# A mixed Mamba, mixture-of-experts and attention stack on one core: the step sizes dt of the first block made in two batches, first-layer weights centred by one product, biases added by one-hot products

## The chip, the cores and the metric

The kernel runs on one core of a Trainium2 chip, as one launch. The metric is the device time of that core in microseconds. Each sequence of the batch (8 sequences of 512 tokens, 128 features) passes through four blocks, with a layer norm before and after each.

## What is computed

```python
x = x + ln(L0_attn(ln(x)))   # Mamba-like block: in_proj, causal conv of 4 taps, scan over time
x = x + ln(L0_ffn(ln(x)))    # top-2 of 8 experts, h = z @ W1[e].T + b1[e], gated, then Wo
x = x + ln(L1_attn(ln(x)))   # grouped quadratic plus linear attention; Wh, Wqk, ln_w, ln_b
x = x + ln(L1_ffn(ln(x)))    # gated FFN with int8 weights

# inside L0_attn, per token and head (4 heads)
dt = softplus(dt_raw + dt_bias)              # dt_raw: 4 columns of in_proj
dA = exp(-exp(A_log) * dt)
h  = h * dA + (dt * x_conv) * B;  y = h . C  # the scan
x_conv = silu(conv(x_ssm) + conv_b)
```

The scan is done in chunks of 128 tokens: for a chunk one needs dt, and the running sum of -exp(A_log)*dt from the chunk's start ("cum" below). Layer norms are folded into the weights: a weight matrix is centred over its 128 inputs (its column means are taken out), and a norm's bias enters as a constant row.

## The kernel before, in words

Everything is laid out with 128 partitions. Each engine's program is written out by hand in its own order, with semaphores between the engines; nothing is scheduled by a tool. An engine never passes a waiting instruction. ACT is ScalarE, DVE VectorE, POOL GpSimd, PE TensorE.

**The load stage** (`stage0` on each engine) runs once per sequence, while x and the expert weights W1 arrive in pairs. For sequence i: DVE takes mean and variance (L1085, L1092), GpSimd turns variances into reciprocal roots with a power (`scales`, L497 to L508), ACT normalises into Z (L752), PE transposes Z (L1777), ACT copies the result to XT_hi (L732) and DVE keeps the rest as XT_lo (L1128). XT_hi and XT_lo with w_in_hi and w_in_lo give a product in three parts (L1760 to L1762). Beside that, expert i's W1 is centred: PE forms minus its column means (L1843) and the mean of its bias row (L1844), DVE adds them to W1 (L1343, `folded`), ACT copies to w1_hi (L779), DVE keeps the rest (L1331). PE ends a sequence with eight small products for dt_raw (L1852, L1854). Between these PE runs products whose result nobody reads (`keep_busy`, L1767): 2 ahead of each sequence's transposes and 3 ahead of its dt products.

**Between the loads and the scan** ("the middle" below) the kernel makes dt for all sequences at once: [128 x 128] tiles `tails` (`sm`), 128 columns = 32 chunks x 4 heads. DVE adds the bias (L1388, L1389), ACT takes |v| and exp(-|v|) (L799, L801), then DVE evaluates log(1+e) as a polynomial, each step waiting for the one before (L1391 to L1403, six of them at L1398). PE sums dt over each chunk (L1981, L1982), DVE splits the sums into three bf16 parts (L1417 to L1428), PE transposes them (L1986), SP moves them through DRAM into `parts` (L407, L409). Around it stand the first sequence's own steps. PE projects it in six pieces (`projA(0, k)`, each three products): k = 0, 1 give the two halves of x, 2 and 3 are B and C, 4 and 5 are the two halves of z. Half 0 of the convolution is done by DVE from PSUM (L1411, `convA`), half 1 by GpSimd from three products with the taps that ACT makes (L812; L617, `conv2_made`). ACT: tap (L807), tanh of both halves (L832, waits for `conv_made`, `conv2_made`), copies of B and C (L842), tanh of z (L848). DVE: `xcA` (L1451), `gzA` (L1456), `add_biases` (L1436 to L1438). PE: `pairsA` (L1909), and `bias_products` (L1866 to L1869), which fold the third block's norm bias into w4s. PE waits for a bank's reader before it writes the bank again: projA(0, 2) waits for the convolution of DVE, projA(0, 4) for ACT's copy of B.

**The scan** (`stageA`, 8 sequences x 4 chunks) starts with `chunk_in(0, 0)`: PE transposes the chunk's x (L1891), ACT copies B (L855), DVE forms dt*x (L1467), GpSimd weighs it (L605), and PE multiplies (L1942). The other blocks follow. Two splits of later blocks' weights stand on ACT ahead of the first chunk's successors (L900) and on GpSimd after the first sequence (L655).

## Time and profile before

| | us |
|---|---|
| median of 3 runs | 615.86 |
| lowest and highest | 609.64, 627.09 |
| the profiled execution | 621.32 |
| its span, first to last instruction | 619.6 |
| PE busy in the span | 511.1 (82%) |
| DVE busy | 471.3 (76%) |
| POOL busy | 329.7 (53%) |
| ACT busy | 281.6 (45%) |

The sums of busy time say little here, since the change touches only the first 90 us of the span. There the views by stretch and in order of time are to be read: the chain of waits, which names at each moment the instruction on which the end depends, and the instructions of one engine by start time. In a chain row the first number is the start, the second how long the chain stays there. In a timeline row the first number is the start, the second the duration; names are output<-input, then shapes. Durations of matmuls overlap: the distance of two starts is what one costs.

### The profile page before, as it was taken

How to read it: one execution, taken by the hardware profiler on the slowest of the kernel's cores; microseconds unless marked ns; L12 is line 12 of the kernel's file. 1: busy time of each engine (PE TensorE's matmuls, PEld its weight loads, DVE VectorE, ACT ScalarE, POOL GpSimd, SP SyncE). 2: the span in 40 equal slices, each digit the busy share in tenths (PEclk: the TensorE clock that was granted, in tenths of full speed). 3: DMA queues.
4: the chain of work that ended last, by engine and by line, in shares of the span. 5: the costliest groups of instructions: out<-in, count | busy, mean ns of one | idle time of the engine just before them, and what ended most of it. 6: DMA issues, size and time to landing. Idle time of an engine off the chain costs nothing.

```text
span 619.6 us, 10927 instructions
## 1 busy us (share of the span) xinstructions
PE 511.1 (82%) x3094; PEld 416.4 (67%) x3111; DVE 471.3 (76%) x1726; ACT 281.6 (45%) x608; POOL 329.7 (53%) x384
## 2 busy tenths in 40 slices
PE   6997899998888888685779677688998998879991
PEld 2553787786776767564556455577888888768881
DVE  2668679999989898775455446768898987699974
ACT  3663555654534541142334334354544655545540
POOL 6576167636876877455433266537677332233432
PEclk9899799999999996787889797778998999999997
DMA  7500499960000101233347563312122000000111
GB/s 215 180 1 1 132 285 286 285 182 10 18 27 10 35 13 32 85 104 123 127 146 220 179 198 114 111 35 60 44 69 60 10 2 1 1 2 19 34 35 51
DMA packets 74155, 54.87 MB, mean 89 GB/s; under 512 B 5614, under 2 KB 69614, under 8 KB 74095
## 3 DMA queue, kind: packets, MB, share of 16 engines
q1 hardware_dynamic: 68976, 41.58, 22.6%
q0 software_dynamic: 5120, 12.59, 7.0%
q8 instruction: 26, 0.43, 0.3%
q14 instruction: 33, 0.27, 0.1%
HBM read 19.70 MB, written 34.45 MB: 87 GB/s over the span
## 4 chain that ended last, share of the span: by engine, by line
PE 43%; DVE 26%; issue 15%; POOL 9%; ACT 3%; another core or an unknown queue 3%; DVEq 0%; POOLq 0%; ACTq 0%
PE ps L1760 5%; PE ps L1762 5%; PE ps L1761 4%; POOL z_rows L532 3%; PE ps L2126 2%; PE ps L2192 2%; DVE X L1109 2%; DVE rstats_t L1147 2%; DVE ZT_lo L1128 2%; POOL rstds L517 2%; PE ps L2194 2%; PE ps L2146 1%; PE ps L2117 1%; DVE work L1411 1%
## 5 line engine op out<-in xcount | busy, mean ns | idle before, releaser
L545 POOL DMA_INDIRECT shared_buf<-g_rows,back x64 | 64.1, 1002 | 51.0 <-DVE shared_buf L1571 19.0
L532 POOL DMA_INDIRECT z_rows<-Z,dest x64 | 64.8, 1013 | 27.2 <-issue 16.6
L1760 PE MATMUL ps<-w_hi,ZT_hi 128*128 (+1 forms) x110 | 49.9, 454 | 23.1 <-DVE ZT_lo L1554 13.8
L517 POOL TENSOR_TENSOR rstds<-vars_t,mhalf 128x4 f32<-128x4 f32 (+1 forms) x24 | 31.0, 1293 | 56.6 <-DVE vars_t L1096 29.3
L752 ACT ACTIVATE Z<-X,shift,rstds 128x128 f32<-128x128 f32 x128 | 53.3, 483 | 16.8 <-DVE shift L1073 8.0
L918 ACT ACTIVATE half_tanh<-ps 128x256 f32<-128x256 f32 x78 | 29.1, 384 | 68.9 <-PE ps L1762 43.4
L1562 DVE SCALAR_TENSOR_TENSOR slot_g<-half_tanh,ps 128x256 f32<-128x256 f32 x78 | 31.8, 417 | 35.4 <-ACT half_tanh L918 22.5
L522 POOL TENSOR_TENSOR res_rstd<-rvar,mhalf 128x4 f32<-128x4 f32 x24 | 25.2, 1050 | 39.8 <-DVE rvar L1164 39.8
L1760 PEld LDWEIGHTS ps<-w_hi,ZT_hi 128*128 128x128 f32 x110 | 23.4, 213 | 31.2 <-issue 29.5
L1761 PE MATMUL ps<-w_lo,ZT_hi 128*128 (+1 forms) x110 | 43.7, 397 | 0.0
L1762 PE MATMUL ps<-w_hi,ZT_lo 128*128 (+1 forms) x110 | 43.4, 394 | 0.0
L1942 PE MATMUL ps<-dtx,Edec 128*128 128x64 f32 x256 | 35.0, 281 | 1.9 <-DVE tails L1510 1.8
L1942 PEld LDWEIGHTS ps<-dtx,Edec 128*128 128x128 f32 x256 | 32.4, 198 | 2.9 <-issue 2.7
L1085 DVE BATCH_NORM_STATS2 stats_t<-X 128x6 f32<-128x128 f32 x128 | 27.8, 279 | 4.9 <-DMA X<-in_x 4.7
L605 POOL TENSOR_TENSOR wdtx<-dtx,etail_t 128x256 f32<-128x256 f32 x24 | 14.7, 614 | 29.5 <-DVE dtx L1467 24.4
L1147 DVE BATCH_NORM_STATS2 rstats_t<-RES 128x6 f32<-128x128 f32 x128 | 27.7, 279 | 3.3 <-ACT RES L1026 2.7
L1109 DVE SCALAR_TENSOR_TENSOR X<-RES,res_rstd,X 128x128 f32<-128x128 f32 x96 | 28.7, 359 | 0.3
L858 ACT ACTIVATE Edec<-ps 128x512 f32<-128x512 f32 x32 | 19.2, 599 | 21.1 <-PE ps L1900 21.1
L1760 PE MATMUL ps<-XT_hi,w_in_hi 128*128 128x512 f32 x48 | 24.9, 518 | 3.0 <-ACT Bf L842 1.3
L1762 PEld LDWEIGHTS ps<-w_hi,ZT_lo 128*128 128x128 f32 x110 | 23.2, 211 | 4.3
L2126 PE MATMUL ps<-out_weights,slot_zs 128*128 128x128 f32 x128 | 17.5, 294 | 9.9 <-DVE ZT_lo L1128 9.9
L2053 PEld LDWEIGHTS ps<-out_weights,accT 128*128 128x128 f32 x128 | 19.8, 201 | 8.4 <-ACT accT L925 5.9
(311 smaller groups left out, 1612.3 us busy)
## 6 DMA issues: line engine op xcount, KB each, us to landing
z_rows<-zero SPq DMA_DIRECT2D x34, 512.0 KB, 6.7
g_rows<-slot_g SPq DMA_DIRECT2D x38, 256.0 KB
slot_zs<-z_rows SPq DMA_DIRECT2D x78, 64.0 KB
X<-in_x SPq DMA_DIRECT2D x4, 512.0 KB, 6.4
RES<-in_W1T SPq DMA_DIRECT2D x4, 512.0 KB, 5.2
out<-X SPq DMA_DIRECT2D x8, 256.0 KB, 2.3
z_rows<-Z,dest POOLq DMA_INDIRECT x64
shared_buf<-g_rows,back POOLq DMA_INDIRECT x64
```

What stands on the lines that cost most here:

```text
L517: pool.tensor_tensor(rstds[:, 0:k], vars_t[:, 0:k], mhalf[:, 0:k], ALU.pow).then_inc(zpow_made, 1)
L532: pool.indirect_dma_start(z_rows[group(i)], bass.IndirectOffsetOnAxis(ap=dest[:, i, k, c:c + 1], axis=0), Zr[i % 4][:, c], None).then_inc( ...
L545: pool.indirect_dma_start(got[:, c, k], None, g_rows[group(i)], bass.IndirectOffsetOnAxis(ap=back[:, i, k, c:c + 1], axis=0))\
L752: act.activation(dst[:, c], X[:, i, c], ACT.Identity, bias=shift[:, c:c + 1], scale=rstds[:, k, c:c + 1]).then_inc(z_made, 1)
L1109: ins = dve.scalar_tensor_tensor(X[:, i, c], RES[:, i, c], res_rstd[:, i, c:c + 1], X[:, i, c], ALU.mult, ALU.add)
L1147: dve.bn_stats(rstats_t[:, c], RES[:, i, c]).then_inc(rstats_made, 1)
L1562: dve.scalar_tensor_tensor(slot_g[:, r % 8], half_tanh[:, n % 4], 1.0, bank(H_BANKS[n % 4])[:, 0:HID], ALU.add, ALU.mult).then_inc(g_made, 1)
L1760: pe.matmul(dst, lh, rh, start=start, stop=False)
L1761: pe.matmul(dst, lh, rl, start=False, stop=False)
L1762: return pe.matmul(dst, ll, rh, start=False, stop=stop)
L1942: ins = pe.matmul(bank(6)[:, h * HD:(h + 1) * HD], Mdec[:, c % 2, h], dtx[:, c % 2, h * HD:(h + 1) * HD], start=True, stop=True)
L2126: ins = pe.matmul(bank(5)[:, cols(c)], og[:, half, cols(c)], w_att[:, half], start=half == 0, stop=half == 1)
```

## The change

The dt of sequences 0 to 3 (batch 0) and of 4 to 7 (batch 1) are made apart, in [128 x 64] tiles. Batch 0's polynomial stands on DVE within `stage0` of sequences 4 to 7. Batch 1's stands on GpSimd (`late_dt`, 19 steps, each waiting for the last); DVE gives it the quotient's denominator between the convolution's steps. W1 is centred by one product with the matrix I - 1/128 whose result ACT and DVE read straight from PSUM, and b1 is added by two products with a one-hot [8 x 128] operand; DVE no longer rewrites W1. ACT prepares the one-hots and b1's halves. One filler in place of three stands ahead of a sequence's dt products, and the ten of the middle go. The powers' inputs move from GpSimd to DVE; small weight work moves from DVE to GpSimd and ACT.

```diff
@@ ACT, start @@
             act.activation(expA[:], alog[:], ACT.Exp).then_inc(expA_made, 1)
+            act.wait_ge(consts, 1)
+            for k in range(2):
+                act.activation(one_hot[k], ident[0:EXPERTS, 4 * k:4 * k + 4].unsqueeze(2).to_broadcast([EXPERTS, 4, P]), ACT.Copy)\
+                   .then_inc(bias_made, 1)
+            act.activation(b1_avg, b1r, ACT.Copy, scale=1.0 / P).then_inc(bias_made, 1)
+            act.wait_ge(bias_made, 3)
+            act.activation(b1_hi, b1_avg, ACT.Copy).then_inc(bias_made, 1)
             act.wait_ge(set_v, 1)
             act.activation(w_in_hi[:], w_in[:], ACT.Copy).then_inc(set_a, 1)
...
@@ ACT, after the loads @@
+            cum_exp(0)
+            dt_exp(1)
             def tapA(i, half):
...
@@ ACT, around the first sequence of the scan @@
+            cum_exp(1)
             decayA(0, 0)
-            for n, (h, w) in enumerate(((wff_hi, wff), (w4_hi, w4s))):
-                act.wait_ge(set_v, (7, 9)[n])
-                act.activation(h[:], w[:], ACT.Copy).then_inc(set_a, 1)
+            act.wait_ge(weights_loaded, 16 * NLOADS)
+            act.activation(out_weights[:, 0:4], out_weights[:, 0:4], ACT.Copy, scale=0.5).then_inc(weights_made, 1)
             stageA(0, 0, first=True)
+            act.activation(wffn[:], wffn_i, ACT.Copy).then_inc(weights_made, 1)
+            act.wait_ge(set_v, 6)
+            act.activation(w4_hi[:], w4s[:], ACT.Copy).then_inc(set_a, 1)
+            act.wait_ge(weights_made, 2)
+            act.activation(wff_hi[:], wff, ACT.Copy).then_inc(set_a, 1)
@@ POOL @@
+            power0(7)
...
+            def late_dt():
+                m = sm[1]
+                dt = dt_t[:, SEQS // 2:].rearrange("p s c h -> p (s c h)")
+                pool.wait_ge(step_v, 21)
+                step(pool.tensor_tensor(m[:, 7], m[:, 2], m[:, 6], ALU.mult))
+                step(pool.tensor_tensor(m[:, 5], m[:, 7], m[:, 7], ALU.mult))
+                step(pool.tensor_scalar(m[:, 6], m[:, 5], 1.0 / 15, 1.0 / 13, ALU.mult, ALU.add))
+                for k in (11, 9, 7, 5, 3):
+                    step(pool.tensor_tensor(m[:, 6], m[:, 6], m[:, 5], ALU.mult))
+                    step(pool.tensor_scalar(m[:, 6], m[:, 6], 1.0 / k, None, ALU.add))
...
@@ DVE, batch 0 and the parts of both batches @@
+            def dt_steps(part):
...
+                elif part == 1:
+                    step(dve.tensor_scalar(m[:, 6], m[:, 5], 1.0 / 15, None, ALU.mult))
+                    for k in (13, 11, 9, 7, 5, 3):
+                        step(dve.scalar_tensor_tensor(m[:, 6], m[:, 6], 1.0 / k, m[:, 5], ALU.add, ALU.mult))
...
+            def cum_parts(b):
+                m, cum = sm[b], bank(CUM_BANKS[b])
+                done = 6 * b
+                dve.wait_ge(cum_in_psum, 2 * b + 2)
+                dve.tensor_copy(m[:, 3], cum[:, 0:HALF]).then_inc(cum_copied, 1)
...
@@ DVE, load stage and after @@
-                dve.wait_ge(fold_made, i + 1)
-                dve.tensor_tensor(w1[:, i, :], w1[:, i, :], bank(par), ALU.add).then_inc(folded, 1)
+                if i == 4:
+                    dt_in(0)
+                if i > 4:
+                    dt_steps(i - 5)
+                if i > 0:
+                    w1lo(i - 1)
...
+            w1lo(SEQS - 1)
+            cum_parts(0)
+            dt_in(1)
             convA(0, 1)
+            dve.wait_ge(step_a, 4)
+            step(dve.tensor_scalar(sm[1][:, 5], sm[1][:, 2], 2.0, None, ALU.add))
+            step(dve.reciprocal(sm[1][:, 6], sm[1][:, 5]))
             convA(0, 2)
+            convA(0, 3)
+            parts_rows(0)
...
             xcA(0, 0, 0)
             xcA(0, 0, 1)
-            add_biases()
             gzA(0, 0, 0)
             gzA(0, 0, 1)
+            add_biases()
+            cum_parts(1)
+            parts_rows(1)
             chunk_in(0, 0)
@@ PE, load stage @@
-                pe.matmul(bank(par), negavg, w1[:, i, :], start=True, stop=False)
-                pe.matmul(bank(par), avgrow, b1r[:, i, :], start=False, stop=True).then_inc(fold_made, 1)
-                keep_busy(3, 6)
+                if i > 1:
+                    pe.wait_ge(w1lo_made, i - 1)
+                pe.matmul(bank(i % 2), centre, w1[:, i, :], start=True, stop=False)
+                pe.wait_ge(bias_made, 5)
+                pe.matmul(bank(i % 2), one_hot[i // 4][:, i % 4], b1_hi, start=False, stop=False)
+                pe.matmul(bank(i % 2), one_hot[i // 4][:, i % 4], b1_lo, start=False, stop=True).then_inc(fold_made, 1)
+                keep_busy(1 if i > 0 else 0, 6)
@@ PE, the middle @@
             projA(0, 0)
             projA(0, 1)
-            bias_products()
-            keep_busy(10, 3)
-            pe.wait_ge(step_v, 17)
...
+            dt_cum(0)
+            for k in range(2, 4):
+                projA(0, k)
+            parts_T(0)
+            for k in range(4, 6):
+                projA(0, k)
+            pe.wait_ge(lo_made, SEQS)
+            pairsA(0, 0)
+            bias_products()
+            dt_cum(1)
+            pe.wait_ge(cumexp_made, 6)
+            parts_T(1)
@@ PE, bias_products @@
-                    pe.matmul(dst, avgrow, b4r[:, part], start=False, stop=False)
-                    pe.matmul(dst, negavg, w4s[:, part], start=False, stop=True)
+                    pe.matmul(dst, avgrow, b4r[:, part], start=False, stop=True)
```

**GpSimd, from the last power of the load stage to the first sequence's convolution.** Before (`near` and `before` are columns of w_in):

```order
L592 TENSOR_SCALAR headrows_neg<-headrows 128x512 [waits set_g]
L594 MEMSET w_in 128x128 [waits set_g]
L595 MEMSET w_in 128x128
L598 MEMSET w_in 32x32 [waits fillers]
L598 MEMSET w_in 32x64
L598 MEMSET w_in 32x96
L598 MEMSET w_in 32x128
L617 TENSOR_TENSOR work<-work,taps 128x511 [waits A_taps,A_tap,fillers]
```

Now (Z is batch 1's working tile, fourteen of its nineteen steps are left out):

```order
L607 TENSOR_SCALAR headrows_neg<-headrows 128x512 [waits set_g]
L621 TENSOR_TENSOR Z<-Z 128x64 [waits step_v]
L622 TENSOR_TENSOR Z<-Z 128x64 [waits step_p]
L623 TENSOR_SCALAR Z<-Z 128x64 [waits step_p]
...
L631 TENSOR_TENSOR dt_t<-Z 128x64 [waits step_p]
L632 TENSOR_TENSOR Z<-dt_t,expA 128x64 [waits step_p]
L639 AFFINE_SELECT upto<-upto 128x64 [waits consts,step_p]
L641 AFFINE_SELECT earlier<-onesb 128x128
...
L646 MEMSET w_in 32x128
L665 TENSOR_TENSOR work<-work,taps 128x511 [waits A_taps,A_tap,fillers]
```

The 19 steps stand ahead of the convolution's first instruction, and their first waits for DVE (step_v).

**PE, from the last projection of z to the first chunk of the scan.** Before, the bias products stand ahead of the cumulative sums (L1981), and behind the last projection comes:

```order
L1909 MATMUL ps<-Cf,Bf 128x128 [waits A_M,A_bc,parts_made]
L1909 MATMUL ps<-Cf,Bf 128x128 x3
L1891 MATMUL ps<-ident,work 128x128 [waits A_xc,A_bc,step_a,A_dtx,fillers,rows_moved]
L1891 MATMUL ps<-ident,work 128x128
L1893 MATMUL ps<-ident,Bf 128x128
```

Now:

```order
L2022 MATMUL ps<-Cf0,Bf 128x128 x3
L1975 MATMUL ps<-w4,gz1 128x512 [waits parts_made,weights_loaded,set_v]
L1976 MATMUL ps<-state,squares4 128x512
L1975 MATMUL ps<-w4,gz1 128x128
L1976 MATMUL ps<-state,squares4 128x128
L1977 MATMUL ps<-w4,squares4 128x8
L1932 MATMUL ps<-Z3,squares4 128x64 [waits step_p]
L1933 MATMUL ps<-Z3,squares4 128x64
L1939 MATMUL ps<-identb,Z2 64x128 [waits parts_made,cumexp_made]
L1939 MATMUL ps<-identb,Z2 64x128 x2
L2004 MATMUL ps<-ident,work 128x128 [waits step_v,A_bc,cumexp_made,A_xc,A_dtx,fillers,rows_moved0]
L2004 MATMUL ps<-ident,work 128x128
```

The bias products, and batch 1's sums and transposes, stand between the pairs and the first chunk.

## Rows read from the trace of the kernel before

**Rows 1.** Chain of waits, one sequence of the load stage: start us, us, what

```profile
27.63 0.47 PE ps L1767 x2
28.10 0.44 PE ps L1777 x4
28.53 0.86 PE ps L1843 x2
29.39 1.05 PE ps L1844 x2
30.44 0.75 PE ps L1767 x3
...
31.98 0.47 PE ps L1767 x2
```

**Rows 2.** Chain of waits, the middle

```profile
50.86 0.32 ACT tails L799
...
51.88 0.96 DVE tails L1392
...
53.78 1.25 DVE tails L1398
55.05 1.14 DVE tails L1398
56.21 1.14 DVE tails L1398
57.38 0.30 DVE tails L1398
...
59.59 0.75 DVE work L1411
...
63.95 0.79 PE ps L1760
...
70.71 0.44 DVE dtx L1467
```

**Rows 3.** Busy us (and count) by stretch: PE, PEld, DVE, ACT, POOL, then clock, DMA

```profile
49.20:63.90 14.70, 9.24 (x39) 4.85 (x39) 13.07 (x29) 4.43 (x11) 6.84 (x11) 0.93 0.00 1
63.90:70.70 6.80, 6.69 (x26) 5.39 (x28) 3.63 (x8) 3.82 (x7) 0.00 (x0) 0.65 0.13 33
```

**Rows 4.** Timeline of ACT: start us, duration, line, op, tiles

```profile
10.15 1.63 ACT L752 ACTIVATE Z<-X,shift,rstds 128x128 f32<-128x128 f32 x4
...
51.42 1.43 ACT L807 ACTIVATE work<-ps,columns 128x512 f32<-128x512 f32 x2
...
71.55 0.83 ACT L900 ACTIVATE wff_hi<-wffn 128x768 fp32r<-128x768 f32 x1
...
89.85 0.28 ACT L855 ACTIVATE state<-ps 128x128 f32<-128x128 f32 x1 [0.16 <-PE ps L1893]
```

**Rows 5.** Timeline of PE, first projections and the bias products

```profile
49.28 0.48 PE L1760 MATMUL ps<-XT_hi,w_in_hi 128*128 128x512 f32 x1
...
50.75 1.02 PE L1866 MATMUL ps<-w,gz 128*128 128x512 f32 x2
...
52.75 1.13 PE L1868 MATMUL ps<-w4s,squares 128*128 128x512 f32 x2
...
54.91 2.32 PE L1767 MATMUL ps<-identb 128*128 128x512 bf16 x10
```

**Rows 6.** GpSimd by form, whole span: busy us, mean ns, idle before it

```profile
L605 POOL TENSOR_TENSOR wdtx<-dtx,etail_t 128x256 f32<-128x256 f32 x24 | 14.7, 614 | 29.5 <-DVE dtx L1467 24.4 <-PE ps L1953 4.7
...
L505 POOL TENSOR_TENSOR rstds<-vars_t,mhalf 128x8 f32<-128x8 f32 x8 | 13.3, 1667 | 6.0 <-ACT Z L752 5.8
...
L617 POOL TENSOR_TENSOR work<-work,taps 128x511 f32<-128x511 f32 x8 | 10.2, 1272 | 2.1 <-ACT taps L812 2.1
...
L592 POOL TENSOR_SCALAR headrows_neg<-headrows 128x512 bf16<-128x512 bf16 x1 | 1.8, 1819 | 0.1
L498 POOL TENSOR_SCALAR vars_t<-mv 128x4 f32<-128x4 f32 x8 | 1.8, 226 | 0.6
```

436 lines of the change are left out of this document (239 added, 197 removed).

## The prediction

> **What bounds the kernel now.** The totals decide nothing, because only the first 90 us change. I read the chain of waits of the load stage first. Between 27.63 and 31.98 us it holds nothing but PE: two fillers (0.47), transposes (0.44), the W1 product (0.86), the bias product (1.05), three fillers (0.75), then the eight dt products [rows 1]. So PE bounds this stage, at 4.35 us a sequence, and two of its pieces do no work that is read. Six such periods, counted back from 49.28, are the sequences 2 to 7.
>
> Then the chain of the middle. It leaves PE for DVE: dt's steps run one by one from 50.86, where ACT takes |v|, to 59.59, where the convolution's first instruction finally starts; then the parts, the rest of the convolution, PE's projections from 63.95, and dt times x at 70.71 [rows 2]. By stretch, DVE is busy 13.07 of 14.70 us there, PE 9.24, and the next stretch has PE at 6.69 of 6.80 us with a granted clock of 0.65 [rows 3]. So 49.28 to 70.71, 21.4 us, hangs on DVE's serial chain. GpSimd is free in it: 6.84 us busy, 3.8 of them its half of the convolution, which is ready long before DVE's half. From 70.71 on the scan keeps its own rhythm, so what reaches its first chunk reaches the end.
>
> **The load stage.** ACT now makes four [8 x 512] copies ahead of w_in_hi, and so ahead of the first normalisation, which starts at 10.15 today [rows 4]. Two 512-column taps take 1.43, so 0.7 each [rows 4]; I take 0.6 for a copy, 2.4 us later. Today the first two sequences idle PE; I take this lag as made up by the third sequence (bounds: 1 us earlier to 1.5 later, since the second power now stands on GpSimd behind b1_lo). From there a sequence loses the 1.05 product and two fillers of 0.25, and gains two products of 0.245 (six stand between 49.28 and 50.75 [rows 5]): 4.35 - 1.05 - 0.5 + 0.49 = 3.3. Six of them save 6.3. DVE loses the addition into W1, gets the powers' inputs, and in the last four sequences 2, 4, 7 and 4 steps of batch 0. At 128 columns a step takes 0.30 [rows 2], at 64 about 0.26, 4.7 us in all with a reciprocal at half of 0.96. Most is covered by the gaps that DVE has per sequence; but PE now waits for w1lo, which stands behind the steps. I charge 1.7. Net -4.6: the first projection at 44.7 in place of 49.28 (42.8 to 46.8).
>
> **The middle.** Now one queue after the other, from 44.7:
> - PE: six products 1.45, batch 0's two sums 0.4: 46.55. The parts follow at once, where before they waited for all of dt: seven DVE steps of 0.23, and two sums for batch 1, 0.5: 48.65.
> - ACT: |v| and exp 0.32 each [rows 2], then the tap 0.7 [rows 4]: 50.0. Convolution step 0.75 on DVE, then add and reciprocal 0.8: 51.55. Only here may GpSimd start.
> - GpSimd, 19 dependent steps of 64 columns. The nearest rows are 0.226 for 4 columns and 0.614 for 256 two-input columns [rows 6]: by the line between them 0.32, and 0.07 for a completion, 0.39. Bounds: 0.25 (no growth with columns), and 0.5 by the one-input row of 1.819 for 512 [rows 6]. 7.4 us (4.75 to 9.5): 58.95. Then six small instructions that stood before the convolution anyway, 1.35: 60.3.
> - Its half of the convolution, three instructions of at most 1.27 [rows 6], 3.8: 64.1, against 63.9 for DVE's half today. DVE's own half is done by 53. This is where I expect the gain to go: **the convolution on GpSimd is queued behind late_dt**, and ACT does not pass its wait for it.
> - Behind that wait stand, on ACT, tanh and the copy of B (1.3: 65.4); on PE, the last two projections, which wait for the copies: 2.6 at half clock, 1.5 at full; half, because PE idles some 9 us before, and the stretch at 0.65 followed a shorter idle [rows 3]: 68.0. Pairs, as much matmul as one W1 product, 0.9: 68.9.
> - bias_products today start at 50.75 and the fillers behind at 54.91, 4.16 us, hidden beside dt [rows 5]. The third products go (L1868 starts at 52.75 and is 1.13 long); 2.9 us stay, and they are now exposed: 71.8.
> - DVE adds the biases, 1.1, and makes batch 1's parts, 1.6: 74.5. Transposes, the chunk's transposes, ACT's copy of B, 1.2: **75.7**, against 70.71. That is +5.0.
>
> SP's two transfers of batch 0's parts are done near 60 and hidden; those of batch 1 are needed at sequence 4. SP holds the clears of z_rows back by some 11 us, ahead of scatters that come much later: nothing.
>
> **The seam.** L900's splits leave the first chunk (0.83 and 0.73, at 71.55); PE had its own work beside them, so I count no gain. With the int32 cast they come back as 2.8 us on ACT behind sequence 0, ahead of L855 at 89.85, which waited 0.16 only [rows 4]. Bounds 0 to 2.8; I take 1.0, since the copy's user comes later.
>
> **The sum.** -4.6 on loads, +9.6 in the middle (31.0 for 21.4), +1.0: +6.0. The profiled execution took 621.32 and goes to 627.3; it lies 5.5 over the median of 615.86, so the median goes to **621.9**. All ends together: loads 42.8, steps 0.25, full clock, no seam give -0.6; loads 46.8, steps 0.5, the bias products at half clock too, a full seam give +14.
>
> **A rule against it.** Of the six L1398 steps three took 1.25, 1.14 and 1.14, the next 0.30 [rows 2]; the long ones ran while GpSimd's L617, 1.27 long [rows 6], was on. The Trainium skill (SBUF — State Buffer, two separate sides) says that a DVE instruction with two SBUF inputs and a GpSimd one exclude each other for the whole instruction. By that rule, the trace agrees: a step waits for the one it meets. Now batch 0's steps stand beside the powers, 1.667 each [rows 6]. This is the second rival.
>
> **Rivals.**
> 1. *GpSimd's steps end nothing.* If they cost nothing at all, the same queue gives 51.55 + 1.35 + 3.8 = 56.7 for the convolution and 68.3 for dt times x, -2.4; with the loads at their best, full clock and no seam -5.4: **610.5**. For it: DVE's chain of 9 us really leaves, and the fillers too. Against: 19 dependent steps cannot be free. Between this and the forecast lies all that is only mis-sized. Chance 0.22.
> 2. *Slower by more than 2%: the steps collide.* Each of batch 0's ten two-input steps that meets a GpSimd instruction becomes 1.2 instead of 0.3, up to +9 on DVE, whose w1lo PE waits for; late_dt's own steps wait for DVE's in turn. +6 and +8: **630**. It decides from about seven collisions on. For: three of six met one today. Against: GpSimd's load-stage work is short of DVE's, 1.67 in 3.3 us, and other DVE work reads PSUM. Chance 0.13.
> 3. *The load stage does not get shorter,* because DVE or the powers take PE's place at 4.35: +4.6 more, **626.5**. For: DVE has about 3 us of work in a period of 3.3. Against: the DVE addition of 0.69 leaves. Chance 0.12.
>
> The forecast itself, +1 to +10, has 0.48; 0.05 is left for things unseen.
>
> **Numbers.** Runs of the kernel before spread from 609.64 to 627.09, so 2%, 12 us, is about what a measurement can tell from no change. Range: low 609, below rival 1 and its spread; high 633, beyond rival 2. Faster by over 2% needs more than rival 1 holds: 0.04. Slower by over 2% needs rival 2, or rival 3 with the forecast's upper end: 0.12. Within 2%: 0.84.
>
> **What would show it.** Right: projection of sequence 0 near 44.7; sequences 3.3 to 3.7 us apart; late_dt from about 51.5, 0.39 a step; L665 (the convolution) behind it; ACT's tanh waiting for POOL by 8 us or more; dt times x near 75.7. Wrong: L665 ready before 58, the chain of the middle on another engine, two-input DVE steps of over 1 us in the loads, or a load stage still at 4.35.

## The result, and the profile after

The changed kernel is slower. Ten executions took 630.92 to 657.5 us with a median of 637.23, the kernel before beside them 620.61 (609.64 to 627.72, 10). The ratio is 1.0328, with a 95% interval of 1.0254 to 1.0403; two further measurements gave 1.0303 and 1.0293. Forecast was a time within 2%, 621.9 us, and +6.0 against the profiled execution of before; the profiled execution of the changed kernel took 635.57 us (span 633.8), +14.2. Of the 15.3 us between 621.9 and 637.23, 4.8 are the base: three executions had given the kernel before a median of 615.86, ten gave 620.61. Medians here are of all executions, while the ratios leave out executions more than 1.5% over their kernel's fastest, so a kernel that is often slow in the loads has a milder ratio than its medians (f2 below: 1.0111, where its medians give 1.0235).

The load stage first, TensorE's timeline over one sequence (start us, duration, line, operation); it answers to [rows 1]. L1859 is now the filler, L1869 the transposes, L1950 the centring product, L1952 and L1953 the one-hot products:

```profile
27.35 0.60 PE L1859 MATMUL ps<-identb 128*128 128x512 bf16 x2
27.79 0.60 PE L1869 MATMUL ps<-ident,Z 128*128 128x128 f32 x4
28.23 1.02 PE L1950 MATMUL ps<-RES,squares 128*128 128x512 f32 x2
29.18 0.49 PE L1952 MATMUL ps<-w_hi,wff_hi 8*128 8x512 f32 x1
29.52 0.39 PE L1953 MATMUL ps<-w_lo,wff_hi 8*128 8x512 f32 x1
29.84 0.39 PE L1859 MATMUL ps<-identb 128*128 128x512 bf16 x1
...
30.88 0.60 PE L1859 MATMUL ps<-identb 128*128 128x512 bf16 x2
```

A period is 3.53 us (27.35 to 30.88) for 4.35 before. From start to start the centring product takes 0.95, the two one-hot products 0.34 and 0.32; before it was 0.86, and 1.05 for the bias product. The first projection starts at 46.17 for 49.28 [rows 5].

Now GpSimd in the middle. Its timeline holds the late dt, the small instructions behind it, and its half of the convolution (L665, the same work as L617 in [rows 6]):

```profile
53.09 0.32 POOL L621 TENSOR_TENSOR Z<-Z 128x64 f32<-128x64 f32 x1 [13.13 <-DVE Z L1520]
53.49 0.29 POOL L622 TENSOR_TENSOR Z<-Z 128x64 f32<-128x64 f32 x1
...
58.50 0.69 POOL L627 TENSOR_TENSOR Z<-Z 128x64 f32<-128x64 f32 x1
...
60.85 0.29 POOL L632 TENSOR_TENSOR Z<-dt_t,expA 128x64 f32<-128x64 f32 x1
...
62.77 1.26 POOL L665 TENSOR_TENSOR work<-work,taps 128x511 f32<-128x511 f32 x1
64.10 1.08 POOL L665 TENSOR_TENSOR work<-work,add 128x510 f32<-128x510 f32 x1
65.26 1.08 POOL L665 TENSOR_TENSOR work<-work,z 128x509 f32<-128x509 f32 x1
```

Nineteen steps take from 53.09 to 61.14, 8.1 us: 0.43 each from start to start. One of them (58.50) took 0.69; it ran beside a DVE instruction with two inputs in SBUF (L1542, at 58.33, 0.67 long). Only behind them, at 62.77, does the convolution start, though its first input from ACT has been there since 52.7 and its last since 53.9. The view of waits over 49 to 82 us names who waits behind it (engine and line, releaser: us in total, times, longest):

```profile
ACT work L891 <- POOL work L665: 11.1, 1, 11.1
...
PE ps L1852 <- ACT Bf L901: 9.5, 1, 9.5
```

ACT's tanh waits 11.1 us for GpSimd, TensorE's last two projections 9.5 us for ACT's copy of B. What TensorE then does, and DVE's dt times x (L1558, [rows 2] L1467), in their timelines:

```profile
67.55 0.80 PE L1852 MATMUL ps<-XT_hi,w_in_hi 128*128 128x512 f32 x1 [9.53 <-ACT Bf L901]
...
70.27 1.91 PE L2022 MATMUL ps<-Cf,Bf 128*128 128x128 f32 x8
71.97 1.72 PE L1975 MATMUL ps<-w,gz 128*128 128x512 f32 x2
...
75.51 0.39 PE L1977 MATMUL ps<-w,squares 128*128 128x8 f32 x2
```

```profile
75.93 0.75 DVE L1527 SCALAR_TENSOR_TENSOR w4s<-w,columns,ps 128x512 f32<-128x512 f32 x1 [4.11 <-PE ps L1977]
...
80.40 0.42 DVE L1558 TENSOR_TENSOR dtx<-ps,dt_t 128x256 f32<-128x256 f32 x1 [0.79 <-ACT state L914]
```

So dt times x starts at 80.40 for 70.71. The stretches of the same time and behind it, with TensorE's busy time (and count) and then its granted clock, in place of [rows 3]:

```profile
54.00:67.50 13.50, 3.39 (x9) 0.50 0.03 7
67.50:72.00 4.50, 4.45 (x15) 0.50 0.02 4
72.00:76.40 4.40, 4.39 (x15) 0.84 0.00 0
...
79.10:90.60 11.50, 10.03 (x43) 0.51 0.37 101
90.60:100.20 9.60, 9.55 (x62) 1.00 1.01 287
```

The clock is at 0.50 (1.2 GHz) from 54 to 72 us and again from 79.1 to 90.6, where the scan's first two chunks run; a chunk's products of L2057 start at 84.53, 90.40 and 94.03. In the kernel before the clock was at 1.00 there, and the chunks started at 72.43, 75.54 and 79.14:

```profile
72.40:85.30 12.90, 12.85 (x87) 1.00 1.01 286
```

To compare kernels I read five lengths from each profile: the first projection of sequence 0; from it to the first dt times x; from it to the pairs of sequence 1; from it to the last chunk of the scan (products of L2057, before L1942); and from there to the end of the span.

| kernel | median us | ratio to before (95%) | first proj. | to dt x | to pairs 1 | to last chunk | rest |
|---|---|---|---|---|---|---|---|
| before | 620.61 | | 49.28 | 21.43 | 36.02 | 203.39 | 366.9 |
| before, again (h4) | 621.72 | | 52.79 | 21.68 | 36.27 | 203.63 | 363.6 |
| changed | 637.23 | 1.0328 (1.0254-1.0403) | 46.17 | 34.23 | 54.00 | 223.51 | 364.1 |
| changed, again (h1) | 647.53 | 1.0303 (1.0211-1.0394) | 64.19 | 33.25 | 52.49 | 222.49 | 359.5 |
| changed, third (k2) | 641.76 | 1.0293 (1.0236-1.0351) | 56.50 | 34.72 | 54.53 | 222.24 | 361.8 |
| e1 convolution first | 626.96 | 1.0116 (1.0035-1.0197) | 46.17 | 25.54 | 44.73 | 213.56 | 357.5 |
| e2 bias products early | 645.2 | 1.0367 (1.0293-1.044) | 66.12 | 31.98 | 50.92 | 220.56 | 360.0 |
| e3 nine late steps | 633.41 | 1.0263 (1.0217-1.0309) | 55.87 | 30.41 | 50.23 | 217.38 | 360.2 |
| e4 fillers | 638.5 | | 56.75 | 32.43 | 47.84 | 216.24 | 361.5 |
| f1 load fillers | 634.08 | 1.0135 (1.0048-1.0222) | 50.15 | 33.41 | 52.62 | 222.05 | 361.2 |
| f2 one-hots early | 637.85 | 1.0111 (1.0022-1.0199) | 53.74 | 34.10 | 53.83 | 222.46 | 366.4 |
| f3 both | 630.4 | 1.0141 (1.0068-1.0214) | 46.70 | 34.01 | 53.66 | 222.86 | 357.7 |
| f3 again (h2) | 635.08 | 1.0238 (1.0175-1.0301) | 55.60 | 33.70 | 53.20 | 222.64 | 365.2 |
| g1 f3 + convolution first | 625.72 | 1.0105 (1.0043-1.0168) | 46.37 | 23.62 | 43.97 | 211.41 | 363.6 |
| g2 f3 + fillers in the middle | 635.17 | 1.0153 (1.0053-1.0253) | 55.47 | 34.36 | 49.76 | 217.83 | 362.6 |
| g3 g1 + batch 1 put off | 619.34 | 0.9987 (0.995-1.0023) | 46.45 | 19.55 | 38.76 | 206.13 | 364.7 |
| f4 middle reordered | 619.27 | 0.9895 (0.9796-0.9994) | 46.31 | 16.47 | 39.31 | 207.48 | 363.5 |
| g4 f4 + four moves | 613.79 | 0.9885 (0.9839-0.9931) | 46.77 | 14.13 | 31.96 | 197.51 | 362.0 |
| g4 again (k1) | 611.83 | 0.9801 (0.9732-0.987) | 46.72 | 14.66 | 32.65 | 200.53 | 363.0 |
| h3 before, fewer fillers | 618.3 | 0.9976 (0.9934-1.0018) | 49.52 | 21.64 | 36.20 | 204.58 | 362.3 |

The medians of different groups stand on different chips; the kernel before had 617.45 beside e1 to e4, 623.22 beside f1 to f4, 622.53 beside g1 to g4, 620.5 beside h1 to h4 and 621.64 beside k1 and k2.

Three things stand in the table. The stretch from the first projection to the last chunk is 19 to 20 us longer in the changed kernel in all three profiles (222.2 to 223.5 against 203.4 and 203.6): that is the loss. The first projection moves by up to 18 us between executions of one kernel (46.17 and 64.19). And the rest, the same work in all of them, is anywhere from 357.5 to 366.9.

### The profile page after: what moved, and what is told of

Its sections match the earlier page's. It is cut to its first block, busy times and chain, and to the rows that moved or that the text cites. A ratio compares the mean times of both kernels' runs of the same rounds, so it can differ in the third digit from the quotient of the medians.

```text
span 633.8 us, 10918 instructions
## 1 busy us (share of the span) xinstructions
PE 506.9 (80%) x3068; PEld 417.0 (66%) x3085; DVE 466.3 (74%) x1752; ACT 283.9 (45%) x619; POOL 326.9 (52%) x373
## 4 chain that ended last, share of the span: by engine, by line
PE 40%; DVE 27%; issue 16%; POOL 11%; ACT 4%; DMA 1%; another core or an unknown queue 1%; SPq 0%; DVEq 0%; POOLq 0%; ACTq 0%
PE ps L1852 5%; PE ps L1854 4%; PE ps L1853 4%; POOL z_rows L536 3%; DVE X L1173 2%; DVE rstats_t L1211 2%; PE ps L2057 2%; POOL rstds L521 2%; PE ps L2259 1%; DVE stats_t L1149 1%; PE ps L2330 1%; PE ps L2239 1%; PE ps L2264 1%; DVE work L1514 1%; DVE ZT_lo L1192 1%
## 5 line engine op out<-in xcount | busy, mean ns | idle before, releaser
L549 POOL DMA_INDIRECT shared_buf<-g_rows,back x64 | 62.6, 977 | 52.5 <-DVE shared_buf L1663 19.4
L521 POOL TENSOR_TENSOR rstds<-vars_t,mhalf 128x4 f32<-128x4 f32 (+1 forms) x24 | 31.2, 1299 | 51.5 <-DVE vars_t L1160 27.6
L2057 PE MATMUL ps<-dtx,Edec 128*128 128x64 f32 x256 | 35.3, 283 | 1.9 <-DVE tails L1601 1.9
L2057 PEld LDWEIGHTS ps<-dtx,Edec 128*128 128x128 f32 x256 | 32.9, 201 | 2.7 <-issue 2.5
L1852 PEld LDWEIGHTS ps<-XT_hi,w_in_hi 128*128 128x128 f32 x48 | 9.8, 205 | 24.3 <-ACT Bf L901 14.0
```

What stands on the lines that cost most here:

```text
L521: pool.tensor_tensor(rstds[:, 0:k], vars_t[:, 0:k], mhalf[:, 0:k], ALU.pow).then_inc(zpow_made, 1)
L549: pool.indirect_dma_start(got[:, c, k], None, g_rows[group(i)], bass.IndirectOffsetOnAxis(ap=back[:, i, k, c:c + 1], axis=0))\
L1852: pe.matmul(dst, lh, rh, start=start, stop=False)
L2057: ins = pe.matmul(bank(6)[:, h * HD:(h + 1) * HD], Mdec[:, c % 2, h], dtx[:, c % 2, h * HD:(h + 1) * HD], start=True, stop=True)
```

## The experiments

My theory behind the result: the convolution is queued behind the late dt, what follows is exposed, and the clock falls in the idle time. Rivals: the steps of dt themselves cost the time; the bias products do; or the load stage.

**e1, the convolution first.** On GpSimd:

```diff
-            late_dt()
+            for k in range(1, 4):
+                convA(0, k)
+            late_dt()
...
-            for k in range(1, 4):
-                convA(0, k)
             decayedA(0, 0)
```

> The changed kernel with one move on GpSimd: the three convolution instructions of sequence 0 stand ahead of the 19 steps of batch 1, not behind them. Queue theory (the convolution's place behind those steps is what the middle loses): the convolution ends near 57 instead of 66.35 us, the last projections start near 58.5, dt times x of the first chunk falls from 80.4 to 70 to 72 (the steps now end near 65.5 and PE meets their sums just behind the bias products), and the time falls by 9 to 12 us, to within 8 us of the kernel before. Clock theory (the loss is PE's half clock after idling, whatever causes the idle): PE still idles 4 us or more before the last projections, the clock stays half there, and less than 5 us come back. Exposed-work theory (bias products and batch 1's parts on the path are the loss): they stay on the path, less than 5 us come back.

Dt times x came at 71.71, 8.7 us earlier, and the last chunk 10.0. The median, 626.96, is 9.5 over the kernel before where I expected 8 at most. GpSimd's timeline shows the exchange, and DVE's the end:

```profile
54.70 1.26 POOL L644 TENSOR_TENSOR work<-work,taps 128x511 f32<-128x511 f32 x1 [14.75 <-ACT taps L880]
...
58.25 0.32 POOL L621 TENSOR_TENSOR Z<-Z 128x64 f32<-128x64 f32 x1
...
66.82 0.29 POOL L632 TENSOR_TENSOR Z<-dt_t,expA 128x64 f32<-128x64 f32 x1
```

```profile
71.71 0.42 DVE L1558 TENSOR_TENSOR dtx<-ps,dt_t 128x256 f32<-128x256 f32 x1 [0.79 <-ACT state L914]
```

The queue ahead of the convolution is half of the loss. What ends last now stands behind the late dt as well: batch 1's sums and parts, which the first chunk still waits for.

**e2, the bias products ahead of the last two projections** (so that they lie in its 9.5 us of waiting):

```diff
             parts_T(0)
+            bias_products()
             for k in range(4, 6):
                 projA(0, k)
             pe.wait_ge(lo_made, SEQS)
             pairsA(0, 0)
-            bias_products()
```

> The changed kernel with one move on PE: the bias products stand behind batch 0's transposes and ahead of the last two projections, where PE waits for the copy of B. Queue theory: PE has some 9 us idle there, so the products are hidden and the first chunk's dt times x falls by their own 3.8 to 5.5 us, from 80.4 to 75 to 76.6; the time falls by 4 to 7 us. Clock theory: the same, and more, since the idle before the last projections gets shorter: 6 to 9 us. If the products were hidden already: no change of dt times x.

To dt times x 2.3 us less, 3.0 to the last chunk: under the 3.8 to 5.5 expected. From the last projections to batch 1's sums TensorE takes 3.91 us for 8.20, so the products are hidden; but the last projections start 23.31 us behind the first for 21.38, and this middle began at the half clock, which held until 79 us. The two effects are not separated here. The median rose, and with it came the first sight of something else: its first projection stands at 66.12.

**e3, nine late steps in place of nineteen** (the loop of ten left out, so dt of batch 1 is not the reference's).

```diff
-                for k in (11, 9, 7, 5, 3):
+                for k in ():
```

> The changed kernel, with ten of the 19 steps of batch 1 on GpSimd left out (the middle terms of the series, so dt of sequences 4 to 7 is not exact). Queue theory: a step is 0.42 us on the path, so the convolution's end, the first chunk and the whole time move by 10 x 0.42 = 4.2 us, dt times x from 80.4 to 76.2. If the steps are hidden behind something else: under 1 us.

To dt times x 3.8 us less for ten steps, 0.38 each, and 6.1 to the last chunk. The late dt itself is 4.7 us shorter (62.80 to 66.19), but the convolution's first instruction then met DVE's L1542 and took 2.02 for 1.26. So the steps lie on the path nearly in full; all nineteen are 8.1 us of the queue.

**e4, fillers of TensorE in the middle**: 38 ahead of the fifth projection and 10 ahead of batch 1's transposes:

```diff
             parts_T(0)
+            keep_busy(38, 7)
...
             dt_cum(1)
+            pe.wait_ge(cumexp_made, 3)
+            keep_busy(10, 4)
             pe.wait_ge(cumexp_made, 6)
```

> The changed kernel with fillers on PE in its two idle stretches of the middle: 38 products ahead of the last two projections, 10 behind batch 1's sums; the load stage keeps its single filler. Clock theory: PE runs at full clock from 67.5 us on, the projections take 1.5 instead of 2.6, pairs 0.9 instead of 1.7, the first chunks of the scan (79 to 90.6 at half clock) gain 3 us; dt times x falls from 80.4 to 77.5 to 78.5, the pairs of sequence 1 from 100.2 to 94 to 96, the time by 5 to 7 us. Queue theory: the convolution still ends at 66.35 and the clock is a consequence worth at most those 5 us, a third of what was lost. If the fillers outlast the wait they cost what they gain.

Dt times x 1.8 us earlier, but the pairs of sequence 1 6.2 and the last chunk 7.3: fillers in waits shorten what comes after the waits. The median, 638.5, did not fall; the load stage was at the half clock until 47 us.

The next experiments are about the load stage, since three of the four profiles above had TensorE at the clock 0.50 through much of it.

**f1, three fillers ahead of the dt products** in every sequence, as before the change; **f2, the one-hot copies ahead of ACT's wait for its loads**; **f3, both**, and 34 fillers at the start for 22:

```diff
-                keep_busy(1 if i > 0 else 0, 6)
+                keep_busy(3, 6)
...
+            act.wait_ge(consts, 1)
+            for k in range(2):
+                act.activation(one_hot[k], ...)
             act.wait_ge(early_loaded, 16 * NEARLY)
...
-            keep_busy(22, 6)
+            keep_busy(34, 6)
```

> The changed kernel with three fillers of TensorE ahead of the dt products of every sequence, as the kernel before had them (the change left one, and none in sequence 0). Clock theory: the load stage of the changed kernel runs in some executions at the granted clock 0.50 from 18 us to beyond 40 us (first projection at 55.9, 56.8 and 66.1 in three of five profiles, 46.2 in the other two), because TensorE has less to do in it; with the fillers back the granted clock is 1.00 from 24 us on, the first projection starts at 49 to 51, and the median falls by 0 to 5 us under the changed kernel's 637.2 with a narrower spread (under 8 us). Exposed-work theory: the load stage costs what its instructions cost, so two fillers of 0.21 in eight sequences add 3.6 us: 641, and the spread stays. If the half clock comes from the idle stretches ahead of 18 us (2.9 and 1.9 us) rather than from the fillers, this kernel still shows first projections beyond 56.

> The changed kernel with the two one-hot copies of ACT ahead of its wait for the early loads, so that only two of the four copies stand before w_in_hi. The first normalisation starts near 10.9 in place of 11.98, TensorE's idle time ahead of its first transposes shrinks from 2.9 to about 1.8 us. Clock theory (idle at the start decides): the granted clock at 22 to 40 us is 1.00 in most executions, median 628 to 633. Exposed-work theory: 1.1 us less at most, 636. If fillers decide, the spread stays as wide as the changed kernel's (630.9 to 657.5).

> Both: three fillers in every sequence, the one-hot copies early, and 34 fillers in place of 22 ahead of the first transposes, so that TensorE has no idle stretch of more than 1.5 us ahead of 17 us. Clock theory: first projection at 48.5 to 50 in every execution, as in the kernel before; the middle stays as in the changed kernel (dt times x 34 us after the first projection): 634 to 638 with a spread under 6 us. Exposed-work theory: +2.5 us, 640. Should the spread stay wide with the first projection at 50, the spread comes from the middle and the first chunks, not from the loads.

In f1 the clock was 0.50 until 24 us and the first projection came at 50.15; in f2 until 40 us and 53.74; in f3 never, and 46.70, with three fillers a sequence: beside the changed kernel's 46.17 they cost 0.5 us there. From there on all three are the changed kernel. None met its numbers in full: f1 spread over 14.5 us where I expected under 8; f2's clock was to be up from 22 us and its median 628 to 633, and it was 637.85 with a spread of 17; f3's 630.4 was below what either theory gave. So the load stage is separate from the loss of 20 us. These are TensorE's stretches in the changed kernel's second profile (h1) and in f3:

```profile
18.00:22.00 4.00, 4.00 (x15) 0.50 1.02 349
...
30.00:40.00 10.00, 10.00 (x32) 0.50 0.01 2
40.00:62.00 22.00, 22.00 (x64) 0.50 0.00 1
62.00:66.00 4.00, 4.00 (x22) 1.00 0.00 0
```

```profile
30.00:40.00 10.00, 9.84 (x54) 1.00 0.01 2
```

TensorE was busy for 22.00 of 22.00 us from 40 to 62, and the clock stayed at 1.2 GHz; a sequence took 6.64 us there for 3.53.

**h1 to h4.** The changed kernel and f3 on one chip, the kernel before with the change's fillers alone, and the kernel before a second time. h3's edit:

```diff
-                keep_busy(2, 6)
+                if i > 0:
+                    keep_busy(2, 6)
...
-                keep_busy(3, 6)
+                keep_busy(1 if i > 0 else 0, 6)
```

> The changed kernel once more, on the same chip as the three kernels beside it. In six profiles of kernels with its load stage (the changed one, e1, e2, e3, e4, f2) four had a granted clock of 0.50 through part of 18 to 45 us and the first projection at 53.7 to 66.1, two had it at 46.17. Clock theory: this run shows the half clock in the loads with a chance of two in three, its executions spread over 15 us or more, and its median stands 4 to 8 us over f3's on the same chip. Placement theory (the load stage costs the same everywhere, the difference to f3 was the chip): medians within 2 us.

> f3 once more (the changed kernel with three fillers in each sequence, the one-hots early, 34 fillers at the start). Of five profiles with this load stage (f3, f4, g1, g3, g4, and g2 as the sixth) only g2 had the half clock. Clock theory: first projection at 46.4 to 46.8, median 630 to 632, spread under 8 us, below the changed kernel. Placement theory: as the changed kernel.

> The kernel before with the load-stage fillers of the changed one: one in place of three ahead of the dt products, none in sequence 0, and none ahead of sequence 0's transposes; its bias product, its start and its middle stay. Clock theory, fillers decide: the load stage, at full clock 0.5 us shorter a sequence and so 3 to 4 us in all, falls to the half clock in about half of the executions, first projection at 45.5 in the good case and beyond 53 in the other; spread over 12 us, median 0 to +6. If the changed kernel's longer idle stretches at the start (2.9 and 1.9 us against 1.3 and 1.1) decide and not the fillers, every execution is 3 us faster than the kernel before: 0.995.

> A second profile of the kernel before. Clock theory: granted clock 1.00 from 24 us, first projection at 49 to 50, as in its first profile. If it shows the half clock in the loads too, then the state is no property of the change. Beyond 253 us its time may differ by 5 us or more from the first profile (366.9 us from the last chunk to the end there; 357.4 to 366.4 in thirteen kernels that all run the same work behind that point).

Fillers do not decide: h3 is 0.9976 of the kernel before (0.9934 to 1.0018), and in its one profile the half clock ended at 28 us, as in h4's, which keeps all its fillers. h2 missed what was expected: 635.08 and a first projection at 55.60, for 630 to 632 and at most 46.8; its clock was at 0.50 from 17 to 37 us with all of f3's fillers. The state is no property of the change either, since h4 had it from 18 to 28 us (17 to 21 in before's first profile). It lasts longer, though: to 22, 22, 40, 42, 47, 47, 62 and beyond 66 us in the eight profiles with the changed load stage, to 37 in two of f3's kind and not at all in six. h3's first projection, at 49.52, is at neither place expected, and few fillers saved nothing that can be told from the spread. h1 and h2 differ by 12.4 us in the median where 4 to 8 were expected, but their ratios overlap, 1.0303 (1.0211 to 1.0394) and 1.0238 (1.0175 to 1.0301). The direction is likely, the size open.

**g1 to g4, on f3's load stage.** g1 adds e1's move. g2 adds fillers in all three gaps of the middle (26, 38 and 10). g3 is g1 with batch 1's sums and parts in the first two chunks of sequence 0, and GpSimd's weight splits (L708) back behind sequence 0. **f4** has besides ACT's taps and DVE's convolution ahead of dt's exponentials and the parts, the bias products ahead of batch 0's transposes, and DVE's addition of their result moved up behind the convolution. On TensorE, g2 and g3 in short:

```diff
             dt_cum(0)
+            keep_busy(26, 7)        # g2, and e4's two
...
-            dt_cum(1)               # g3, ahead of the first chunk
-            pe.wait_ge(cumexp_made, 6)
-            parts_T(1)
...
+                if t == 0:          # g3, in the chunk's step
+                    dt_cum(1)
+                if t == 1:
+                    pe.wait_ge(cumexp_made, 6)
+                    parts_T(1)
```

f4's order of DVE and ACT:

```diff
-            cum_exp(0)
-            dt_exp(1)
             for half in range(2):
                 tapA(0, half)
+            cum_exp(0)
+            dt_exp(1)
...
-            cum_parts(0)
-            dt_in(1)
...
             convA(0, 3)
+            cum_parts(0)
+            dt_in(1)
             parts_rows(0)
```

> The load stage of f3 (fillers and early one-hots), and GpSimd's half of the convolution ahead of the late dt, nothing else. Queue theory: dt times x falls from 34 us behind the first projection (f3) to 25.5 (as in e1: 46.17 and 71.71), so 8.5 us leave f3's 630.4 as long as the clock of the first chunks is the same: 620 to 623, about 0 over the kernel before. Clock theory: with the load stage steady the spread is under 8 us; what is left over the kernel before is the half clock of the first two chunks. Rival (the queue was only one of two equal waits): 626 or more.

> f3 with fillers of TensorE in the gaps of the middle: 26 ahead of the third projection, 38 ahead of the fifth, 10 ahead of batch 1's transposes. The late dt stays ahead of the convolution. Clock theory: the granted clock is 1.00 from 54 us through the first chunks; last projections, pairs and bias products take 1.5, 0.9 and 2.9 us in place of 2.6, 1.7 and 5.1; dt times x 30 us behind the first projection in place of 34, and the first two chunks 3 us each in place of 6: 6 to 9 us under f3's 630.4, so 621 to 625. Exposed-work theory without a clock: the fillers stand in waits that are there anyway, no change, 630. If only the queue counts, this stays within 2 us of f3.

> g1 with batch 1's sums and parts moved into the first two chunks of sequence 0, and the splits of the later weights back behind sequence 0. Exposed-work theory: batch 1 (2.5 us of sums, parts and transposes and their waits, 65.4 to 70.5 in e1) leaves the path to the first chunk, and the shorter idle stretches keep the clock up; dt times x 21 to 23 us behind the first projection, but the late dt's end at 67 on GpSimd still holds the first weighting and the masks: 614 to 618. If GpSimd's late dt bounds the first chunk, dt times x moves and the second one does not (as in f4, 62.8 and 68.9): no gain over g1 beyond the splits' 1.7, 619.

> A version put together from what the profiles show: the load stage of the run before this one, ACT's taps of sequence 0 ahead of the exponentials of dt, DVE's half of the convolution ahead of the parts, GpSimd's half ahead of the late dt, the bias products in TensorE's gap behind the cumulative sums, batch 1's sums and parts in the first two chunks of sequence 0, and the splits of the later weights back behind sequence 0. Queue theory: taps from 50.5 (they wait for the second projection alone), GpSimd's half done at 57.5, bias products hidden before that, dt times x 10 to 14 us behind the first projection in place of 34: 62 to 65 us, and the first chunks at full clock; 605 to 614 us, below the kernel before. Clock theory alone: the chunks stay at half clock whatever the order of the middle, and then 618 to 625. Exposed work: the late dt, 8.2 us on GpSimd, now stands ahead of the first chunk's weighting and takes back up to 3 us.

g1: 11.5 us less than f3 to the last chunk, 10.4 of them ahead of dt times x; its 1.0105 leaves 6.5 us over the kernel before where I expected none. In e1, which has the same middle, the clock was 0.53 from 71 to 81 us, in the first chunks. g3: another 5.3, and level with the kernel before. Its dt times x came earlier than expected (19.55 for 21 to 23), but its median, 619.34, is 1 to 5 us above the 614 to 618 expected. It is the 619 of the rival by which the late dt holds the first chunk, though against that rival the second dt times x moved too, from 73.45 to 68.41. g2 missed: dt times x at 34.36 for an expected 30, and a median of 635.17 for 621 to 625, with its load stage at the half clock from 17 to 37 us. Its gain of 5.0 us to the last chunk does not show in the ratio (1.0153, f3 1.0141 and 1.0238). TensorE's timeline:

```profile
65.81 8.38 PE L1859 MATMUL ps<-identb 128*128 128x512 bf16 x38
77.16 0.51 PE L1852 MATMUL ps<-XT_hi,w_in_hi 128*128 128x512 f32 x1 [2.97 <-ACT Bf L901]
...
84.71 4.01 PE L1859 MATMUL ps<-identb 128*128 128x512 bf16 x10
```

The clock held through the fillers (8.38 us) and the first of the last projections, fell at 78 us, and the ten fillers at the half clock then took 4.01 and stood in the way. What came behind gained as the theory had it: from dt times x to the pairs of sequence 1 15.40 us for f3's 19.65 (14.59 in the kernel before); e4, with the same fillers there, had 15.41. So 4.3 of the 5 us lost in the first chunks are the clock's. For the other 0.8 this row of g2 names a likely cause:

```profile
91.39 0.41 PE L2004 MATMUL ps<-ident,work 128*128 128x128 f32 x2 [1.25 <-ACT out_weights L959]
```

TensorE waits 1.25 us between the first two chunks for the scaling of the output weights, small weight work that the change moved from DVE to ACT ahead of the scan. The kernel before waits 0.26 at this place. The same 1.25 stands at this place in every profile with the change's parts, g4 and k1 too, except f4, where a longer wait covers it. No run takes it away.

In f4 dt times x came 17.8 us earlier than in the changed kernel, the second one only 6 us after it. That fell short of what was expected (16.47 us behind the first projection for 10 to 14, and a median of 619.27 for 605 to 614). TensorE's and GpSimd's timelines name the reason:

```profile
67.58 0.66 PE L2005 MATMUL ps<-ident,work 128*128 128x128 f32 x2 [4.49 <-POOL earlier L652]
```

```profile
67.02 0.30 POOL L652 TENSOR_SCALAR_AFFINE_SELECT earlier<-onesb 128x128 bf16<-128x128 bf16 x1
...
68.31 0.61 POOL L664 TENSOR_TENSOR wdtx<-dtx,etail_t 128x256 f32<-128x256 f32 x1
```

TensorE waits for a mask (L652), two instructions of 0.3 us that stand behind the late dt. **g4** puts them ahead of it, cuts the late dt in two around the first weighting, moves batch 1's |v| and exp up and the bias products and parts ahead of the third projection. It also has ACT's copies of B and C ahead of tanh and some of DVE's small work in another order, so its gain is that of all of them together:

```diff
-            late_dt()
+            late_dt(0)
             decayedA(0, 0)
+            late_dt(1)
...
             dt_cum(0)
-            for k in range(2, 4):
-                projA(0, k)
             bias_products()
             pe.wait_ge(cumexp_made, 3)
             parts_T(0)
+            for k in range(2, 4):
+                projA(0, k)
```

> f4 with four more moves: the two masks ahead of the late dt on GpSimd (TensorE waited for them from 63.1 to 67.6), the late dt in two parts around the first weighting, batch 1's |v| and exp directly behind the taps, and the bias products and the parts ahead of the third projection. Prediction from f4's timeline: late dt from 53.5, dt times x at 58 to 60 and the second one at 61.5 to 63.5 in place of 62.78 and 68.85; the first four chunks 5 to 6 us earlier, 607 to 613 on a chip where the kernel before takes 617 to 623. If the late dt's second part holds the second weighting, 2 us less of it. Rival: the parts' transfers by way of memory (to 61.9 in f4) bound the first chunk, then dt times x stays at 60 or more.

> g4 again, on another chip, beside the changed kernel and the kernel before. Queue and clock theory: 0.985 to 0.993 of the kernel before, 3.5 to 5 per cent under the changed kernel. If its load stage falls to the half clock in the profiled execution (as in f3's second run), the first projection comes at 53 or later, and the span from there to the last chunk is 197 to 199 us all the same (197.5 in g4, 203.4 in the kernel before).

> The changed kernel a third time. From the first projection to the last chunk 222 to 224 us (223.57 and 222.49 so far; 203.39 and 203.63 in the two profiles of the kernel before), whatever the clock of the load stage; the first projection anywhere between 46 and 66. Median 1.025 to 1.045 of the kernel before.

```profile
60.80 0.40 POOL L637 TENSOR_SCALAR Z<-Z 128x64 f32<-128x64 f32 x1
61.44 0.61 POOL L666 TENSOR_TENSOR wdtx<-dtx,etail_t 128x256 f32<-128x256 f32 x1 [0.24 <-POOL Z L637]
62.01 0.32 POOL L639 TENSOR_TENSOR Z<-Z 128x64 f32<-128x64 f32 x1
```

```profile
60.90 0.41 DVE L1561 TENSOR_TENSOR dtx<-ps,dt_t 128x256 f32<-128x256 f32 x1
...
63.23 0.42 DVE L1561 TENSOR_TENSOR dtx<-ps,dt_t 128x256 f32<-128x256 f32 x1 [0.82 <-ACT state L916]
```

The second dt times x stands at 63.23, as expected; dt times x at 60.90 is 0.9 later than expected. The rival for that case, the parts' transfers through memory, does not hold it: TensorE's transposes follow the pairs at 59.89 without a wait, while in f4 they waited 0.74 us for the transfer. The projections ahead of them ran at the half clock again (54 to 58 us), which is the likely reason. g4 takes 0.9885 of the kernel before (0.9839 to 0.9931) and 0.9801 (0.9732 to 0.987) on a second chip: the change's parts, in another order, beat both kernels, the one before by 1 to 2%. The median of 613.79 is just above the 607 to 613 expected. The second ratio is better than the 0.985 to 0.993 expected, but its profile had 200.5 us to the last chunk for 197 to 199; the half clock lasted from 53 to 60 us in it, 55 to 58 in the first.

## Why the prediction was wrong

**Right: the mechanism of the middle, link by link.** Measured from the first projection, the late dt was to start at +6.9 and did at +6.9; the convolution was to be ready at +19.4 and was at +20.2; ACT's wait for it was forecast as 8 us or more and was 11.1; the convolution stood behind the late dt. e1 shows that this queue is the path: moving it gives back 8.7 to 10.4 us. Rival 1 is refuted by e3 (ten steps, 3.8 us). Rival 2, the collisions, did not come in the changed kernel: batch 0's steps of two inputs took 0.21 to 0.23 in the loads, one 0.60, and one of the nineteen steps on GpSimd was held up, by 0.37. Rival 3 fell with the period of 3.53.

**Terms of the middle mis-sized, +3.2.** Forecast 31.0 from projection to dt times x, measured 34.2. A step cost 0.43 and not 0.39 (+0.7). The pairs took 1.7 for 0.9, since the half clock that I charged to the projections alone went on; the bias products 3.8 for 2.9 (3.2 at the full clock, in g4); the way from parts to dt times x 1.8 for 1.2. GpSimd's half of the convolution was charged at 3.8, with all three instructions at 1.27, and took 3.6; its two later ones are 1.08 long.

**The step that failed: "the scan keeps its own rhythm, so what reaches its first chunk reaches the end".** Dt times x was 9.7 us late, the last chunk 17.0. Of the 7.3 between, 5.2 lie in sequence 0 (19.77 us from dt times x to the pairs of sequence 1 for 14.59), and 4.3 of these are the clock: it is at 0.51 from 79.1 to 90.6 us, and fillers take them away (g2; e4 4.4). For the rest the trace names TensorE's wait of 1.25 us for ACT's scaling of the output weights, 0.26 before, which no run tests; the forecast had priced the splits that leave the first chunk and not this copy, which comes in. I had counted the half clock where TensorE had idled, for the two projections behind the gap, and never asked what it ran into. Another 1.8 lie between the pairs of sequences 2 and 3. I had priced the moved splits on ACT only, as the seam (1.0, and it cost nothing: 19.54 us from sequence 1 to 2 for 19.75). But their GpSimd halves moved too. Timelines of GpSimd and DVE:

```profile
125.44 1.55 POOL L708 TENSOR_TENSOR w_lo<-w4s,w_hi 128x640 fp32r<-128x640 f32 x1
126.96 1.79 POOL L708 TENSOR_TENSOR wff_lo<-wffn,wff_hi 128x768 fp32r<-128x768 f32 x1
128.85 1.01 POOL L521 TENSOR_TENSOR rstds<-vars_t,mhalf 128x4 f32<-128x4 f32 x1
```

```profile
127.09 1.68 DVE L1160 TENSOR_SCALAR vars_t<-mv 128x4 f32<-128x4 f32 x1
128.69 0.41 DVE L1558 TENSOR_TENSOR dtx<-ps,dt_t 128x256 f32<-128x256 f32 x1
```

The two splits, 1.55 and 1.79 long, hold up the power (L521) of the gate and a four-element DVE instruction (L1160), which took 1.68 beside them. g3, which moves them back, has 21.39 us there for 22.75 (20.99 before); f4, g4 and k1, which do so too, have 21.36 to 21.39.

**The load term, -4.6 at 44.7.** At its best it was -3.1: the period was 3.53 and not 3.3, with 0.66 for the one-hot products in place of 0.49 and 0.09 more for the centring product. But that held only at full clock, and I had read the kernel before from a single profile, in which the clock was down from 17 to 21 us alone. Of eight profiles with the changed load stage two had 46.17, the other six 53.7 to 66.1; two of the kernel before had 49.28 and 52.79. So this term has the wrong sign in most of these profiles. That it spreads the changed kernel's executions over 27 us and lifts the medians of h1 and k2 is likely: of its twelve executions on record the one with the highest mean clock, 0.931, took 626.94 us and the one with the lowest, 0.867, 657.5. But it is not shown, as only profiled executions show where their time lies. The sum against the profiled execution: loads +1.5 over the forecast, middle +3.2, scan +6.3 (7.3 less the seam's 1.0), rest -2.8, which is +8.2 on +6.0; 14.2 was measured.

**The clock in the loads.** The trace shows 48 us at 1.2 GHz in h1, the last 22 of them with TensorE busy throughout (65 us in e2). The Trainium skill (TensorE: Matmul & The Clock Gate, Part 1: The HAM clock gate) says that the half rate is the idle default and that sustained activity lifts it. By that rule the loads of h1 would have been back at 2.4 GHz early and its first projection near 46 in place of 64.19; the trace does not agree. The same page has a caveat (Seeing it yourself) that the gate's trace events are unreliable and that it has been seen stuck at a quarter. Here it is the half, and it is real time: a sequence takes 6.64 us for 3.53. What holds it is open here.

The collision of the forecast's second rival turned up in f4, where the parts of batch 0 came to lie beside GpSimd's convolution. DVE's timeline, and GpSimd's at the same time:

```profile
51.27 1.16 DVE L1457 TENSOR_TENSOR tails<-tails,wdtx 128x64 f32<-128x64 f32 x1
52.47 1.10 DVE L1459 CAST wdtx<-tails 128x64 bf16<-128x64 f32 x1
53.60 0.22 DVE L1461 TENSOR_TENSOR tails<-tails,wdtx 128x64 f32<-128x64 f32 x1
```

```profile
51.26 1.09 POOL L644 TENSOR_TENSOR work<-work,add 128x510 f32<-128x510 f32 x1
52.43 1.08 POOL L644 TENSOR_TENSOR work<-work,z 128x509 f32<-128x509 f32 x1
```

A 64-column instruction takes 1.16 and a cast 1.10 where they meet GpSimd's 1.09 and 1.08, 0.22 and 0.20 where they don't. By the rule named in the prediction, the trace agrees: the Trainium skill (SBUF — State Buffer, Who interferes with whom) lists casts and tensor_scalar, where their operands allow the two-port modes, beside the two-input instructions, and its lock for the whole instruction also gives L1160 above, which ended at 128.77 when GpSimd's split ended at 128.75.

## What to carry to other kernels

Work that goes to an idle engine goes into a queue: before pricing it, list what stands behind it there and move that ahead, here 3.6 us of convolution and two masks ahead of 8.1 us of steps. List as well what is put into a queue ahead of the critical work: one scaling of 0.6 us holds TensorE for 1.25 us in nearly every version here. A wait of TensorE can cost twice, once itself and once in what runs after it (here 9.5 us, and 4.3 behind it that fillers gave back); price the stretch behind each new gap at both levels of the clock. And take the length of a stage from several profiles before a term of five microseconds rests on it.

## What the runs showed of the hardware

- The granted clock stayed at 0.50 for 48 us of the load stage in h1 and for 65 us in e2, in h1 with TensorE busy for all of the 44 us from 18 us on, and at 1.00 throughout in six profiles of f3's kind, while two of the same kind had it down from 17 to 37 us. Fewer fillers alone did not make it longer (h3), and more of them with a shorter idle time at the start did not keep it away (h2); its cause stays open.
- A dependent 64-column step on GpSimd costs 0.43 us from start to start: 0.29 to 0.32 for two inputs, 0.24 to 0.38 for one, and 0.08 until the next. Beside DVE instructions with two SBUF inputs one such step took 0.69 in the changed kernel and 1.56 in e1 (GpSimd at 59.77, DVE's L1542 from 59.80).
- The same 360 us of work behind the scan took 357.5 to 366.9 in twenty profiles; no kernel here changed that work. In its first 20 us alone the granted clock was anywhere from 0.51 (e4) to 0.91 (f1), and the two longest, of the kernel before and f2, had 66 and 73 us of it at the half clock, the two shortest, of e1 and f3, 56 and 49.
- A four-element DVE instruction took 1.68 us beside GpSimd's [128 x 768] subtraction.
